# The first batch prepared in halves, the modulation between the queries, and the low parts of the last shared tiles made in the expert cycles

## The edit

- The moments of batch 0 are made in two halves of four groups, each with its own power on POOL; DVE now normalises both halves (before, ACT did the first).
- POOL sets `ones` and finishes `ident` first, and TensorE waits for these alone instead of for all constants. It runs 14 products of `ones` with `ones` before the first columns.
- The reciprocals of the location weights are cut otherwise: two blocks of 128 columns, one, one, two and two, between the splits of batch 0. Both mirrors of `lw` move behind the first score products.
- The modulation's two products stand one before and one behind the queries; its evacuation is waited for by the first value product, not by the first scores. On POOL it comes before the deviations of batch 1, not behind.
- The moments and the shift of batch 1 are made between the weightings of batch 0.
- The low parts of the 8 last shared tiles are made during the first three expert cycles, in the `q_hi` and `q_lo` buffers of the attention. The high parts are still made in each tile's turn by ACT, and once more early, in `back_hi`, to subtract them. The loops of ACT and DVE begin at cycle 3 (before: 0 and 1).

The diff, cut:

```diff
+BACK_CYCLES = (SHARED_TILES - FRONT + RING - 1) // RING
+WARM = 14
+        back_lo = [q[:, i * TILE:(i + 1) * TILE] for q in (*q_hi, *q_lo) for i in range(2)]
+        back_hi = sb("back_hi", [D, TILE], F32R)
...
 # POOL
+            step(nc.gpsimd.memset(ones[:, :], 1.0), wait=False)
+            assert step.n == ONES_SET
             step(nc.gpsimd.memset(minus_half[:, :], -0.5), wait=False)
-            step(nc.gpsimd.memset(ident[:, :], 0.0), wait=False)
+            step(nc.gpsimd.memset(ident[:, :], 0.0))
+            step(nc.gpsimd.affine_select(out=ident[:, :], in_=ident[:, :], compare_op=ALU.not_equal, fill=1.0,
+                                         base=0, pattern=[[-1, P]], channel_multiplier=1), wait=False)
...
-            rstd_1(0, 1)
+            def first_batch_rstd(on, between, done, at):
+
+                pool.wait_ge(on, 1)
+                nc.gpsimd.tensor_scalar(rstd[:, at], moments[:, at, 1], EPS_LN, None, ALU.add).then_inc(between, 1)
+                pool.wait_ge(between, 1)
+                nc.gpsimd.tensor_tensor(rstd[:, at], rstd[:, at], minus_half[:, at], ALU.pow).then_inc(done, 1)
+
+            first_batch_rstd(first_moments, first_pool_step, first_rstd, slice(0, K))
+            first_batch_rstd(ln1_moments, ln1_pool_step, ln1_rstd, LATE_HALF)
...
             clear_own()
+            pool.wait_ge(lw_ready, G)
+            modulation()
             rstd_1(1, 2)
-            modulation()
...
 # ACT
             def modulation():
-                act.wait_ge(mod_ps_ready, 1)
+                act.wait_ge(mod_ps_ready, 2)
...
                 modulation()
-                normalise(1)
                 weights(0, 0)
-                transposed(1, 1, 0)
                 weights(0, 1)
                 weights(0, 2)
+                normalise(1)
                 weights(0, 3)
+                transposed(1, 1, 0)
                 weights(0, 4)
...
-            normalise(0, 0, G // 2)
...
-            with act.Fori(0, CYCLES - 1) as i:
+            def round_back(n):
+
+                wait(act, back_split, n)
+                nc.scalar.activation(back_hi[:, :], shared_rows(FRONT + n), ACT.Copy).then_inc(back_hi_ready, 1)
+
+            for i in range(BACK_CYCLES):
+                for pos in range(CYCLE):
+                    expert(i, pos)
+                    if pos % 2 == 0 and RING * i + pos // 2 < SHARED_TILES - FRONT:
+                        round_back(RING * i + pos // 2)
+            with act.Fori(BACK_CYCLES, CYCLES - 1) as i:
...
 # DVE
-            location_weights(0)
-            moments_1(0)
+            location_weights(0, 2)
+            first_batch_moments(0, first_step, first_moments)
+            first_batch_moments(K, ln1_step, ln1_moments)
             silu_rest()
-            location_weights(1)
-            shift_1(0, 1)
-            normalise_half()
+            normalise_half(0, first_rstd, ln1_half)
             columns()
+            normalise_half(K, ln1_rstd, ln1_xhat)
             dve.wait_ge(watt_hi_ready, 1)
             nc.vector.tensor_tensor(watt_lo[:, :], watt_sb[:, :], watt_hi[:, :].bitcast(F32), ALU.subtract).then_inc(watt_split, 1)
-            location_weights(2)
+            location_weights(2, 3)
             split_h(0, 0, 0)
             split_h(0, 0, 1)
-            location_weights(3)
-            mirror(0)
+            location_weights(3, 4)
             split_q(0, 0, 0, score[:, 2, :])
             split_q(0, 0, 1, score[:, 3, :])
-            moments_1(1)
-            dve.wait_ge(const_ready, 1)
-            shift_1(1, 2)
+            location_weights(4, 6)
+            location_weights(6, 8)
...
             def first_batch(par):
                 weigh(0, 0)
+                mirror(0)
                 weigh(0, 1)
-                moments_1(2)
+                mirror(1)
+                moments_1(1)
                 weigh(0, 2)
                 weigh(0, 3)
+                dve.wait_ge(const_ready, 1)
+                shift_1(1, 2)
+                moments_1(2)
+                weigh(0, 4)
                 moments_1(3)
-                weigh(0, 4)
...
+            def split_back(n):
+
+                dve.wait_ge(back_hi_ready, n + 1)
+                nc.vector.tensor_tensor(back_lo[n], shared_rows(FRONT + n), back_hi[:, :].bitcast(F32), ALU.subtract).then_inc(back_split, 1)
+
+            for i in range(BACK_CYCLES):
+                for pos in range(CYCLE):
+                    expert(i, pos)
...
+                    if pos % 2 == 1 and RING * i + pos // 2 < SHARED_TILES - FRONT:
+                        split_back(RING * i + pos // 2)
+            with dve.Fori(BACK_CYCLES, CYCLES - 1) as i:
...
-            def last_x(i):
-                n = FRONT + ROW_TILES + i
-                split_x(n, n % 2, shared_rows(FRONT + i))
...
 # PE
             def first_batch(par):
-                pe.wait_ge(mod_evac, 1)
                 scores(0, par, 0)
                 scores(0, par, 1)
+                mirror(0)
                 scores(0, par, 2)
+                mirror(1)
+                pe.wait_ge(mod_evac, 1)
+                pe.wait_ge(const_ready, 1)
+                values(0, par, 0)
                 scores(0, par, 3)
+                values(0, par, 1)
+                scores(0, par, 4)
+                values(0, par, 2)
+                scores(0, par, 5)
                 pe.wait_ge(mirrored, 2)
                 transpose_h(1, 0)
...
+            pe.wait_ge(const_step, ONES_SET)
+            for _ in range(WARM):
+                nc.tensor.matmul(score[:, 3, 0:P], ones[:, :], ones[:, :], start=True, stop=True)
             columns()
-            pe.wait_ge(const_ready, 1)
+            pe.wait_ge(const_step, IDENT_SET)
             transpose_h(0, 0, score[:, 0, :])
             transpose_h(0, 1, score[:, 1, :])
-            mirror(0)
+            modulation(0)
             pe.wait_ge(watt_split, 1)
             queries(0, 0, 0, score[:, 2, :])
             queries(0, 0, 1, score[:, 3, :])
-            modulation()
-            mirror(1)
+            modulation(1)
             batches(pe, batch)
...
             def last_up(i):
-                n = FRONT + ROW_TILES + i
-                up(n, 1 + ROW_TILES, n % 2, (1 + ROW_TILES) % 2)
+                n, w_par = FRONT + ROW_TILES + i, (1 + ROW_TILES) % 2
+                pe.wait_ge(w_split, 2 + ROW_TILES)
+                pe.wait_ge(x_hi_ready, n + 1)
+                for c in range(C):
+                    if c % PART == 0:
+                        pe.wait_ge(hidden_ready, HALVES * (n - 1) + c // PART + 1)
+                    at = slice(c * P, (c + 1) * P)
+                    ins = product(score[:, c, :], (w1_hi[w_par][:, at], w1_lo[w_par][:, at]), (xt_hi[n % 2], back_lo[i]))
+                    if c % PART == PART - 1:
+                        ins.then_inc(up_ready, 1)
```

More of the change, by code:

```diff
@@ L279, in adaln_moe @@
         ln1_half = sem("ln1_half")
+        first_step = sem("first_step")
+        first_moments = sem("first_moments")
+        first_pool_step = sem("first_pool_step")
+        first_rstd = sem("first_rstd")
         ln1_xhat = sem("ln1_xhat")
@@ L334, in adaln_moe @@
         x_split = sem("x_split")
+        back_hi_ready = sem("back_hi_ready")
+        back_split = sem("back_split")
         w_hi_ready = sem("w_hi_ready")
@@ L358, in adaln_moe @@
         ROUTE, CHOOSE = 20, 8
+        ONES_SET, IDENT_SET = 1, 4
+        LATE_HALF = slice(K, G)
         z_at = [h2_t[:, 0:2 * S], h2_t[:, 2 * S:4 * S], work[:, 4 * S:6 * S],
@@ L500, in _ @@
                            base=0, channel_multiplier=-G, allow_small_or_imprecise_dtypes=True).then_inc(distance_ready, 1)
+            step(nc.gpsimd.memset(ones[:, :], 1.0), wait=False)
+            assert step.n == ONES_SET
             step(nc.gpsimd.memset(minus_half[:, :], -0.5), wait=False)
-            step(nc.gpsimd.memset(ident[:, :], 0.0), wait=False)
+            step(nc.gpsimd.memset(ident[:, :], 0.0))
+            step(nc.gpsimd.affine_select(out=ident[:, :], in_=ident[:, :], compare_op=ALU.not_equal, fill=1.0,
+                                         base=0, pattern=[[-1, P]], channel_multiplier=1), wait=False)
+            assert step.n == IDENT_SET
             step(nc.gpsimd.memset(before[:, :], 1.0), wait=False)
             step(nc.gpsimd.memset(pad_rows[:, :, :], 0.0))
-            step(nc.gpsimd.affine_select(out=ident[:, :], in_=ident[:, :], compare_op=ALU.not_equal, fill=1.0,
-                                         base=0, pattern=[[-1, P]], channel_multiplier=1), wait=False)
             step(nc.gpsimd.affine_select(out=before[:, :], in_=before[:, :], compare_op=ALU.is_gt, fill=0.0,
                                          base=0, pattern=[[1, P]], channel_multiplier=-1), wait=False)
-            step(nc.gpsimd.memset(ones[:, :], 1.0), wait=False)
             for rows in normal:
@@ L812, in normalise @@
                 if g0 == 0:
-                    act.wait_ge(ln1_ready, b + 1)
+                    act.wait_ge(ln1_ready, b)
```

(89 more changed lines are left out.)

## The computation

```python
mod = (_silu(c) @ wmod).reshape(8, 6, 1, 128)
sa, ca, ga, sb, cb, gb = mod[:, 0], ..., mod[:, 5]          # ga, gb: |.| at least 0.25
h = _layernorm(x) * (1 + ca) + sa
x_tran = h @ W + b
lw = 1.0 / (|i - j| + EPS) * (i != j)                       # 1024 x 1024
weights = exp(tanh(einsum('bsd,btd->bst', x_tran, h) * lw)) * off_diag
x = x + ga * ((weights / (sum(weights) + EPS)) @ h)
h = _layernorm(x) * (1 + cb) + sb                           # 8192 rows
logits = h @ Wg; top_v, top_i = top_k(logits, 2); top_w = softmax(top_v)
sparse = sum over the two chosen e of top_w * (relu(h @ W1[e] + b1[e]) @ W2[e] + b2[e])
shared = relu(h @ Ws1 + bs1) @ Ws2 + bs2
return x + gb * (sparse + shared)
```

## Where the time went without the edit

| what | before |
|---|---|
| median time of three runs | 650.57 us |
| the profiled execution, its own time | 649.18 us |
| its span in the profile | 647.4 us |
| busy: TensorE (PE) | 610.7 us, 94% |
| busy: VectorE (DVE) | 463.7 us, 72% |
| busy: ScalarE (ACT) | 397.6 us, 61% |
| busy: GpSimd (POOL) | 340.2 us, 53% |
| power of the 8 reciprocal deviations of batch 0 on POOL | from 8.35 us, 1.68 us long |
| four normalisations of batch 0 on ACT / four on DVE | 1.65 us / 1.14 us |
| first score product of batch 0 on PE | starts 21.45 us |
| first weighting on DVE | starts 24.99 us |
| last down product on PE | 636.64 to 640.38 us |
| last addition on DVE | ends 644.95 us |

### Profiler output for the unedited kernel

The page is one execution under the profiler, slowest core; times in us unless marked ns, Lnnn a source line. Parts: engine busy times, 40 slices in busy tenths (PEclk is TensorE's granted clock), DMA queues, the critical chain, the costliest instruction groups (busy, mean ns, idle before and its releaser), DMA issues.

```text
span 647.4 us, 13394 instructions
## 1 busy us (share of the span) xinstructions
PE 610.7 (94%) x4311; PEld 557.6 (86%) x4311; DVE 463.7 (72%) x1415; ACT 397.6 (61%) x635; POOL 340.2 (53%) x341
## 2 busy tenths in 40 slices
PE   3898999999999998986999999999999999999995
PEld 2587988898889897875999999999999999999995
DVE  7889879798989898986785665544545445453788
ACT  3588787878787876554346556565555656555441
POOL 4531614766666666777560565555655556556000
PEclk9899999999999999997999999999999999999999
DMA  7130000111111111111166556656666566601972
GB/s 294 41 163 2 1 1 10 37 34 34 35 34 34 34 34 37 42 43 45 62 203 201 155 180 195 186 176 200 191 210 191 180 197 193 201 29 35 359 306 114
DMA packets 29884, 76.44 MB, mean 118 GB/s; under 512 B 7126, under 2 KB 11374, under 8 KB 29712
## 3 DMA queue, kind: packets, MB, share of 16 engines
q1 hardware_dynamic: 20480, 58.49, 27.8%
q0 software_dynamic: 8640, 16.93, 7.7%
q10 hardware_dynamic: 720, 0.47, 0.2%
HBM read 53.53 MB, written 23.24 MB: 119 GB/s over the span
## 4 chain that ended last, share of the span: by engine, by line
PE 49%; DVE 3%; issue 1%; ACT 0%; ACTq 0%
PE value L1940 24%; PE score L1732 7%; PE score L1734 7%; PE score L1733 7%; PE value L1991 2%; PE misc L1940 1%; PE misc L1991 1%; PE misc L1773 1%; PE value L2030 1%; DVE res L1645 0%; DVE rows_all L1156 0%; ACT work L968 0%; DVE rows_all L1644 0%; DVE rows_all L1643 0%; DVE rows_all L1641 0%
## 5 line engine op out<-in xcount | busy, mean ns | idle before, releaser
L781 POOL DMA_INDIRECT rows_z<-tile_y,tags x138 | 138.7, 1005 | 114.4 <-DVE tile_y L1561 49.4
L1732 PE MATMUL score<-h_hi,h_lo 128*128 128x512 f32 (+1 forms) x252 | 93.9, 373 | 2.3 <-DVE h_hi L1272 1.9
L1760 PE MATMUL value<-w_ring,work 128*128 128x129 f32 x768 | 92.1, 276 | 1.0 <-ACT work L841 1.0
L1760 PEld LDWEIGHTS value<-w_ring,work 128*128 128x128 f32 x768 | 89.7, 192 | 3.2 <-ACT work L841 1.3
L968 ACT ACTIVATE work<-score,w_ring 128x512 f32<-128x512 f32 (+1 forms) x96 | 53.1, 615 | 59.6 <-PE score L1734 54.5
L1734 PE MATMUL score<-h_hi,h_lo 128*128 128x512 f32 (+1 forms) x252 | 88.8, 352 | 0.0
L1733 PE MATMUL score<-h_hi,h_lo 128*128 128x512 f32 (+1 forms) x252 | 88.4, 351 | 0.0
L577 POOL DMA_INDIRECT rows_x<-work,slot x64 | 65.1, 1018 | 39.9 <-issue 15.5
L839 ACT ACTIVATE work<-work 128x1024 f32<-128x1024 f32 x64 | 67.2, 1050 | 26.7 <-DVE work L1169 26.4
L1169 DVE TENSOR_TENSOR work<-score,lw 128x1024 f32<-128x1024 f32 x64 | 76.6, 1215 | 1.8 <-PE score L1734 1.2
L1940 PE MATMUL value<-w_ring,work 128*128 128x128 f32 x640 | 75.4, 275 | 0.0
(11 more groups left out here) (252 smaller groups left out, 1183.4 us busy)
## 6 DMA issues: line engine op xcount, KB each, us to landing
w_ring<-packs SPq DMA_DIRECT2D x24, 578.0 KB, 3.8
rows_all<-packs SPq DMA_DIRECT2D x23, 578.0 KB, 3.9
lw<-rows_x SPq DMA_DIRECT2D x24, 260.0 KB, 3.5
res<-x SPq DMA_DIRECT2D x8, 512.0 KB, 5.8
h_t<-rows_z SPq DMA_DIRECT2D x3, 1024.0 KB, 9.7
mod<-mod_rows SPq DMA_DIRECT2D x1, 2560.0 KB, 10.0
rows_z<-tile_y,tags POOLq DMA_INDIRECT x142
rows_all<-rows_z SPq DMA_DIRECT2D x2, 1024.0 KB, 12.4
```

Source lines behind the costliest of these rows:

```text
L781: nc.gpsimd.indirect_dma_start(rows_z[:, :], bass.IndirectOffsetOnAxis(ap=tags[pos][:, k, 0:1].bitcast(I32), axis=0), tile_y[par][:, k, :] ...
L1732: nc.tensor.matmul(out, a_lo, b_hi, start=True, stop=False)
L1760: ins = nc.tensor.matmul(value[:, s // 3, c0:c0 + D + 1], prob[:, t % 4, s * P:(s + 1) * P], normal[b % 3][:, t, :], start=(t == 0 and s % ...
```

## A guess before measuring

TensorE, busy for 94% of the span, was taken to set the pace, with gains only at the two ends. From 650.6 us, 3 us at the front and 1.5 us in the tail gave 646.1 us, range 643.9 to 648.4 us.

## Timing with the edit

The kernel needs nearly the same time, 0.26% more.

| | before | after |
|---|---|---|
| median (lowest to highest), 31 runs each | 650.05 us (648.69 to 651.57) | 651.69 us (649.77 to 654.58) |
| ratio after to before, 95% interval | | 1.0026 [1.0017, 1.0035] |
| span of the profiled execution | 647.4 us | 649.8 us |

The kernel became 0.26% slower, 1.6 us by the medians; 4.5 us less were forecast, and the time lies above the forecast range of 643.9 to 648.4 us.

The account below looks back on a forecast made before the run.

Parts of the forecast that it names:

- The first weighting starts at 20.6 us, 4.4 us earlier: Front, batch 0 on VectorE: queries' low parts at about 17 us, two reciprocals of 1.75 us, then the first weighting.
- I expect 3 us kept, and later batches simply move: Front: part of the 4.4 us lead is lost to work between weightings; 3 us stay, later batches bound by the same engines.
- My strongest way to the other side: Added VectorE work keeps nothing of the front, roundings cost 0.3 us in eight places, tail gives 1.5: 651.5 us; slower 0.02.
- Expert cycles, zero: Expert stage: eight roundings and eight subtractions of about 0.65 us each enter half-idle engines while TensorE is full; cost zero.
- Tail, 1.5 us: End of kernel: VectorE's 1.97 us wait and 0.69 us low part go; additions end about 1.5 us earlier, the rest is lost.
- TensorE's clock, for which I counted nothing: Start of the kernel: the warming products run while TensorE idles; nothing was counted for them.

## Looking back

### Why the prediction was wrong

The prediction was faster by 4.5 us: 3 us kept at the front, nothing in the expert cycles, 1.5 us in the tail. The kernel became 1.6 us slower.

- **The main cause: TensorE's order in batch 0.** A weighting is VectorE's product of one group's scores with the location weights; batch 0 has eight. While they run, TensorE also makes the two query products of batch 1. Before, the first of them stood ahead of the last score product of batch 0; the change put it behind that score product and a value product, and the second one more value product further back. The last score product waits for the sixth weighting, and the seventh weighting stands on VectorE behind the low part of the queries, which waits for the first query product: a chain through all three engines. VectorE idled 3.79 us there (1.93 us before). The seventh weighting started at 48.05 us (before 45.57 us), the eighth at 52.67 us (before 49.32 us). With the two query products moved forward again, and all else of the change left as it is, the wait was gone, the eighth weighting started at 47.72 us, and the kernel took 647.58 us, a ratio to the kernel before of 0.9953 [0.9937, 0.9969] against 1.0026 [1.0017, 1.0035] for the change as made. So this order turned a gain of 2.3 us (647.58 against 649.91 us) into a loss of 1.6 us (651.69 against 650.05 us); the two changed kernels are 4.1 us apart.
- **How much of the 4.1 us is the order itself.** Part came with a lower clock of TensorE. In two profiled executions that both had the full clock from 40 to 60 us, one of the changed kernel without its warming products and one with the queries forward, the way from the sixth weighting to the reading of batch 0's sums was 18.23 and 15.84 us: 2.4 us for the order. Over whole executions it is alike. Those of each kernel in which TensorE was granted 0.981 to 0.983 of its full clock on average, four each, took 650.1 us on average as the change was made and 647.9 us with the queries forward, 2.2 us less. But the median of that clock was 0.978 for the changed kernel and 0.982 with the queries forward, and the rest of the 4.1 us goes with it. Whether the waits that the order makes bring the lower clock is not shown: without the warming products TensorE had the same waits in batch 0 (2.59 and 2.81 us) and kept the full clock.
- **"The first weighting starts at 20.6 us, 4.4 us earlier".** Right: 20.89 us, 4.10 us earlier (21.71 us in the profiled execution with the queries forward, whose first query products ran at the lower clock).
- **"I expect 3 us kept, and later batches simply move".** This is the step that failed. I followed ScalarE's and VectorE's work behind the first weighting as sums, and put at nothing where the reordered queries stood on TensorE, although the full diff moves them. In place of 3 us kept, batch 0 ended 3.36 us later. That later batches simply move was right, with the sign turned: +3.36 us at the sums of batch 0, +3.31 us at those of batch 3.
- **The size of the lead was taken too large as well.** Moments, a mirror and a shift, 3.3 us of VectorE by my own count, had moved from ahead of the first weighting to behind it. At the same point of VectorE's list, the end of the fifth weighting and the moments of batch 3, the changed kernel was at 34.96 us and the kernel before at 35.74 us: a lead of 0.8 us, not 3 us. Then VectorE waited 1.80 us for ScalarE's rounding of batch 1's transposed half, which the change had moved from behind the first tanh and exp of batch 0 to behind the fourth. That wait is also in the run with the queries forward, and the front gave little even there. The sums of batch 0 were read at 56.25 us, 0.55 us earlier than in the kernel before, and the kernel took 647.58 us against 648.23 us for the kernel before with the tail's part of the change alone (the low parts of the last shared tiles made early): 0.65 us, with intervals (0.9937 to 0.9969 and 0.9958 to 0.9981) that overlap. What the 1.80 us wait alone costs was not tried.
- **That this work goes between the weightings is not what lost the time.** With the moments of batch 1 put back ahead of the first weighting, beside the queries moved forward, the kernel took 649.33 us, ratio 0.9986 [0.9973, 0.9999], about 2 us slower. My strongest way to the other side was that this work starves the engines and that the roundings cost 0.3 us in each of eight places, 651.5 us in all. The measured 651.69 us is near it by chance: the expert cycles lost nothing, and the order on TensorE was not in it.
- **Expert cycles, zero.** Right: from the product that sums the ranks, ahead of the expert tiles, to the last down product 317.83 us before, 317.78 us after, with eight roundings and eight subtractions more.
- **Tail, 1.5 us.** Right, and its mechanism too: from the start of the last down product to the last addition's end 8.31 us before and 6.77 us after, and VectorE, without its low parts, caught up until it waited 3.32 us for the down product of the fifth of the eight last shared tiles (the forecast's tile 4). With the tail's part alone the kernel took 648.23 us against 649.91 us, ratio 0.997 [0.9958, 0.9981].
- **TensorE's clock, for which I counted nothing.** The 14 warming products shortened the first column products from 1.84 to 1.03 us. Without them the first weighting started at 21.86 instead of 20.89 us, but with them and the queries forward it started at 21.71 us, so what they are worth at that point is not settled. The kernel without them took 652.36 us, ratio 1.0038 [1.0024, 1.0052], not distinguishable from the change as made. So they did not cause the loss. In the profiled execution after, the granted clock was 0.83 from 40 to 60 us (1.00 before), and a value product took 3.49 us instead of 1.95 us. That made the wait for the queries longer by about 1.6 us in that execution (3.79 against 2.15 us in one at the full clock).
- **A part of the difference of the two profiles is not explained by the change.** From 305 to 318 us the granted clock was 0.60 in the profile after and 0.81 before; the first down product there took 6.50 instead of 5.31 us, and the distance of the kernels grew from 2.8 to 4.0 us. With the queries forward a like product took 6.43 us and the kernel was still faster than before. How often the changed kernel meets this stays open; its runs scatter more (4.8 us from lowest to highest, 2.9 us before).

The Trainium skill, page "PSUM — Partial Sum Buffer", section "Engine vs sequencer instructions", says that matrix products start and complete in program order. The trace agrees: in the kernel after, the low part that the first query product reads was made at 37.5 us and its PSUM bank was read out at 39.4 us, but the product, behind the score product that waited until 40.85 us, started at 45.68 us.

### What to carry to other kernels

When orders of several engines are changed together, follow every wait around the loop: if product A waits for step n, and step n+1 on the other engine stands behind the result of product B, then B must be issued ahead of A. A lead measured at one milestone is worth only what is left at the same point of each engine's list of work; work that was moved behind the milestone has to be taken off it. A saving behind the last product of a full engine was the safe part here: it came as worked out. When two orders are compared, compare executions at the same granted clock too: here 4.1 us between the medians were 2.2 us at a mean granted clock of 0.981 to 0.983.

### What the runs showed of the hardware

- A VectorE operation on 128x8 elements with two inputs in SBUF (the shift of batch 2) took 2.11 us in the kernel after and ended at 52.75 us, as did the second of GpSimd's two additions of 1,024 columns, which ran from 48.05 to 52.73 us. In the run with the queries forward it took 0.16 us, at 47.65 us, although GpSimd's power on 24 columns was shown from 44.70 to 48.89 us; with the moments moved ahead too it took 0.15 us, at 49.33 us, beside the power from 46.37 to 50.56 us. In the kernel before it took 1.24 us, also beside an addition, so 0.9 us of the eighth weighting's delay came from here. The Trainium skill, page "SBUF — State Buffer", section "SBUF: two separate sides", says that such a VectorE operation and a GpSimd operation that reads SBUF exclude each other for the whole instruction. The trace agrees for the additions; for the power it does not, and the measurement stands. The rows of the kernel after, then of the run with the queries forward:

```profile
48.05 4.68 POOL L574 TENSOR_TENSOR res<-res,mod 128x1024 f32<-128x1024 f32 x2
```

```profile
44.70 4.19 POOL L508 TENSOR_TENSOR rstd<-rstd,minus_half 128x24 f32<-128x24 f32 x1
```

- Of the 7.0 us that TensorE was busy longer (617.7 against 610.7 us), 6.2 us were no work for the result: they are the warming products from 2.12 us on, which ran while the engine had nothing else to do.
